# The accumulator's transposition moved from the start of the next block to the end of it, behind the transposition of the maxima

### What is the reference?

```python
xn = layernorm(x) * gamma + beta                     # x: (1, 4096, 256), fp32
q, k, v = split(einsum('bne,fe->bnf', xn, w_qkv))     # 16 heads of 16
sim = einsum('bhqd,bhkd->bhqk', q * 16 ** -0.5, k)    # causal mask
out = einsum('bhqk,bhkd->bhqd', softmax(sim), v)
x = layernorm(x + out)
h = silu(x @ w1.T * s1) * (x @ w2.T * s2)             # 1024 wide, ternary weights
h = gelu(h @ h1.T * h1s); h = gelu(h @ h2.T * h2s)
x = layernorm(x + h @ w3.T * w3_s)
```

### Which lines change?

For B of 2 and more, `acc` of block B - 2 is put behind `maxT` of block B, in step START[B] - 2, and `out` of block B - 2 in the step after it. Before, `acc` of block B - 1 stood in step START[B] + 1 and its `out` in START[B] + 2. The last two blocks keep their places.

```diff
             last.setdefault(START[B] - MAX_AHEAD, []).append(("neg", B))
-            after.setdefault(START[B] + 1, []).append(("acc", B - 1))
-            last.setdefault(START[B] + 2, []).append(("out", B - 1))
+            if B >= 2:
+                after.setdefault(START[B] - MAX_AHEAD + 1, []).append(("acc", B - 2))
+                last.setdefault(START[B] - MAX_AHEAD + 2, []).append(("out", B - 2))
+        after.setdefault(START[NB - 1] + 1, []).append(("acc", NB - 2))
+        last.setdefault(START[NB - 1] + 2, []).append(("out", NB - 2))
```

### What did one profiled run look like?

How to read it: one execution, slowest core, us unless ns; L and a number is a source line. 1 busy time by engine, 2 the same in 40 slices (tenths; PEclk the granted TensorE clock), 3 DMA queues, 4 the chain that set the end, 5 groups by cost and what they waited for, 6 DMA issues and landing times. The chain is left out here.

```text
span 2327.6 us, 40091 instructions
## 1 busy us (share of the span) xinstructions
PE 2293.5 (99%) x15394; PEld 1408.4 (61%) x15394; DVE 1736.7 (75%) x3755; ACT 1598.4 (69%) x3019; POOL 204.3 (9%) x236
## 2 busy tenths in 40 slices
PE   8999999999999999999999999999899999999998
PEld 4555555555555455555554555554588888888887
DVE  8899998988889887888978889895335444554543
ACT  4677887888989887889878888999523322332332
POOL 3211101011000101000010210001000000000000
PEclk9999999999999999999999999999899999999999
DMA  3110001100000200000021000205400000000000
GB/s 100 28 28 17 4 19 42 35 19 20 19 19 1 57 24 15 20 19 19 1 56 29 22 9 17 74 1 200 147 1 10 1 10 10 10 1 10 10 1 19
DMA packets 38994, 66.47 MB, mean 29 GB/s; under 512 B 9360, under 2 KB 19472, under 8 KB 37392
## 3 DMA queue, kind: packets, MB, share of 16 engines
q1 hardware_dynamic: 35136, 52.35, 8.2%
q0 software_dynamic: 3664, 11.53, 1.6%
HBM read 28.20 MB, written 4.19 MB: 14 GB/s over the span
## 5 line engine op out<-in xcount | busy, mean ns | idle before, releaser
L689 ACT ACTIVATE PR<-bank 128x512 f32<-128x512 f32 (+1 forms) x2176 | 1096.6, 592 | 83.1 <-PE bank L983 74.7
L778 DVE TENSOR_REDUCE pm<-bank 128x1 f32<-128x512 f32 x1493 | 954.4, 683 | 154.0 <-PE bank L957 135.3
L1000 PE MATMUL bank<-PR,V 128*17 128x512 f32 (+3 forms) x4608 | 553.4, 562 | 1.2 <-ACT PR L689 0.9
L1355 PE MATMUL bank<-e_hid,e_h_sb 128*128 128x512 f32 x2048 | 477.7, 395 | 0.0
L978 PE MATMUL bank<-MR,ones 64*128 64x512 f32 (+3 forms) x2304 | 464.3, 384 | 2.5 <-ACT qk_sb L657 0.9
L1355 PEld LDWEIGHTS bank<-e_hid,e_h_sb 128*128 128x128 f32 x2048 | 385.2, 188 | 91.2
L1173 ACT ACTIVATE e_tmp<-bank,e_s_sb 128x512 f32<-128x512 f32 x128 | 88.2, 689 | 341.7 <-PE bank L1355 341.4
L978 PEld LDWEIGHTS bank<-MR,ones 64*128 64x128 f32 x2304 | 236.7, 185 | 75.3 <-ACT PR L689 34.9
L781 DVE CUSTOM_DVE_ANT_0 bank<-bank,below 128x256 f32<-128x256 f32 (+3 forms) x512 | 237.1, 520 | 27.1 <-PE bank L957 25.3
L1296 DVE CAST e_hid<-e_tmp 128x512 fp32r<-128x512 f32 x128 | 54.4, 425 | 258.4 <-ACT e_tmp L1173 258.4
L957 PE MATMUL bank<-KA,QX 64*128 64x512 f32 (+2 forms) x992 | 242.0, 442 | 2.0 <-DVE pm L778 0.4
(11 more groups left out here) (121 smaller groups left out, 1750.8 us busy)
## 6 DMA issues: line engine op xcount, KB each, us to landing
xnT<-in_h_dram SPq DMA_DIRECT2D x8, 1024.0 KB, 5.1
e_h_sb<-in_h_dram POOLq DMA_DIRECT2D x2, 4096.0 KB, 20.0
KA<-qk_hi SPq DMA_DIRECT2D x88, 64.0 KB, 2.3
KA<-qk_lo SPq DMA_DIRECT2D x88, 64.0 KB, 2.2
QX<-qk_hi SPq DMA_DIRECT2D x80, 64.0 KB, 2.3
QX<-qk_lo SPq DMA_DIRECT2D x80, 64.0 KB, 2.3
xres<-in_x_dram SPq DMA_DIRECT2D x8, 512.0 KB, 7.9
out_dram<-e_y SPq DMA_DIRECT2D x7, 512.0 KB, 2.9
```

What stands on the lines that cost most here:

```text
L689: act.activation(PR[:, s % NPB, h, off:QB], ring_bank("score", s, h)[:, off:QB], ACT.Exp).then_inc(exp_done, 1)
L778: dve.reduce_max(pm[:, B % 2, i, a, p, 1 + c:2 + c], bank[:, :], AX.X).then_inc(mx_done, 1)
L1000: last = pe.matmul(ACC[32 * h:32 * h + VW, q:QB], V[:, v_tile(B, tile), GH * (B // NJ % 2) + h, :], PR[:, s % NPB, h, at:at + QB - q], sta ...
L1355: last = pe.matmul(RING[(4 + n) % NR][:, :], w[:, c, P * o:P * (o + 1)], hid[:, (T + layer) % 2, part, c, :], start=(c == 0 and part == 0) ...
```

### How long did it take before?

| | |
|---|---|
| median of 3 runs | 2329.83 us (2328.8 to 2331.21) |
| profiled execution | 2329.17 us, its span 2327.6 us |
| PE busy | 2293.5 us (99%) |
| DVE busy | 1736.7 us (75%) |
| ACT busy | 1598.4 us (69%) |
| POOL busy | 204.3 us (9%) |
| `acc` transpositions (L1009) | 128, from 72.9 to 1645.4 us |
| `maxT` transpositions (L965) | 128, from 28.9 to 1575.0 us |
| relays (L674) | 299 |

### What happened to the run time?

About level: a run takes 0.27% less time than it did.

| | before | after |
|---|---|---|
| median, 10 runs each | 2329.66 us | 2323.99 us |
| lowest to highest | 2328.11 to 2331.21 us | 2322.24 to 2325.19 us |
| span of the profiled execution | 2327.6 us | 2321.3 us |
| relays | 299 | 321 |
| ScalarE busy | 1598.4 us | 1607.4 us |

The ratio is 0.9973, with a 95% interval of 0.9965 to 0.9981: faster by 5.7 us, twice the 2.8 us forecast and inside the range. All of it lies ahead of the feed-forward part, whose first matmul starts 5.97 us earlier in the trace (at 1653.53 before, at 1647.56 after). A change within 0.2% had been given the largest chance (0.44); a gain of over 0.2%, as measured, had been given 0.36.

What follows compares the result with a forecast made beforehand. TensorE was taken as the bound in attention, busy 99% of the span. From 2329.8 us, 1.6 us for the move and 1 us more were taken off, giving 2327 us, range 2319 to 2335.

Steps and rivals of the forecast that it cites:

- TensorE sets the pace, and moved work counts where it goes: Attention: TensorE busy 99% of the span; 27 of 30 moved groups leave a full-width step, giving back 0.59 us each, 15.9 us.
- Four more in one row take 0.53 us, so the move is worth 1.6 us: Behind the maxima's transpositions: four more cost about 0.5 us, 27 x 0.53 = 14.3 us; net TensorE gain about 1.6 us.
- The copy of the sums on ScalarE costs what it gave elsewhere: ScalarE, before 3.40 us of exponentials: the moved 0.40 us copy costs at full weight what it gave where ScalarE had gaps.
- A new relay frees a bank earlier: Freed steps: the first unit behind the product becomes relayed, which frees a bank earlier; no size of its own.
- The way to the other side, VectorE and ScalarE starved in the diagonal steps: Diagonal steps: starved 0.5 us longer, 27 blocks lose 0.4 us each, 10.8 us, giving 2339 us; slower by over 0.2%: 0.20.

### Why was the prediction right in direction and half as large as the gain?

The main cause of the 5.7 us is what the list now has side by side. Four transpositions between a product (exponentials times V) and a unit (scores of a later block, for its maxima) hold TensorE for 0.59 us (799.75 to 800.34 in the kernel before); directly behind the four of the maxima they hold it for 0.44 us. Of the 30 moved groups of four 27 went to another kind of neighbour: 27 x 0.15 = 4.0 us. The second cause is a side effect: 22 more units are relayed (ScalarE copies one of their two PSUM banks), and the step behind each is 0.10 us shorter, 2.2 us. Together 6.2 us; the trace has 5.97 us up to the feed-forward part. Counted step by step without the first 21 steps, the move gave 14.69 - 11.43 = 3.26 us and the relays 2.37 us. With the accumulator's transpositions moved and the relays held as before, the kernel took 2326.24 us, beside 2329.91 us for the kernel before in the same session.

- **TensorE sets the pace, and moved work counts where it goes.** Right. In a step that was left the time fell by the 0.59 us that had been there, and it rose by 0.44 us where they went, in nearly every block.
- **Four more in one row take 0.53 us, so the move is worth 1.6 us.** This is the term that was mis-sized: it was 0.44 us, and the move is worth 4.0 us. The reason given, that the switch to and from the units is paid once, was right, but the price still held the switch to the units: the 0.53 us had been read from the maxima's set in a block where it stood behind the projection of q and k, and it ran to the start of the unit. The line ahead of that set in the kernel before:

```profile
789.75 1.98 PE L918 MATMUL bank<-xnT,wg 128*128 128x512 f32 x4
```

  Single starts show what a lone group pays: the first transposition is followed by the second after 165 ns, those by the next after 109 ns, and the last by the unit after 203 ns. So 4 x 109 = 436 ns are the work, and 56 + 94 = 150 ns are the way in and out. The set that stands in one row with another pays them no second time, and the sum had to be made with 0.44 us. With the transpositions put one step earlier, 13 of them behind the projection of V cost 0.42 to 0.44 us each, and 14 alone behind a product 0.58 to 0.59 us. That settles that the neighbour makes the price, not the place in the block or the time since the accumulator was copied.
- **What the way in and out is.** The Trainium skill, "TensorEngine Tiling (Array Packing)", section "Key Properties", says that a change of the tiling mode drains TensorE. The trace agrees in kind, with those 150 ns: projection, maxima and accumulator use all 128 rows and columns, the product 17 columns, the units 64 rows. The units also differ from the rest in number format (fp32r for fp32), but the format alone is not paid for. The product is fp32 like the transpositions, and the way in behind it is there. And in the feed-forward part of the kernel before, fp32 transpositions stand seven times between fp32r matmuls that use all 128 rows and columns:

```profile
1731.70 0.87 PE L1355 MATMUL bank<-e_hid,e_h_sb 128*128 128x512 f32 x3
1732.41 1.04 PE L1319 MATMUL bank<-ident,e_y 128*128 128x128 f32 x8
1733.20 0.61 PE L1370 MATMUL bank<-QX,e_hid 128*128 128x256 f32 x3
```

  There the second transposition follows the first after 108 to 109 ns, not 165 ns, and the eight take 0.79 us to the next matmul (1732.41 to 1733.20), less than 8 x 109 ns. So what is paid for goes with the rows and columns in use.
- **The copy of the sums on ScalarE costs what it gave elsewhere.** Too dear. In the block read beforehand ScalarE is idle for 0.25 us right behind the copy, at 790.25, still waiting for scores. Beyond the 0.44 us only the three longest blocks of their groups paid more, some 0.14 us each, and got 0.10 us back one step later.
- **A new relay frees a bank earlier.** Right, but not given a price of its own: the sum held 1 us more than the move's 1.6 us, worked out from nothing. It was 0.10 us for each of 22. It is a matter of banks, though, and not of the transpositions having left. With the 22 relays added and all else as before the kernel took 2329.52 us, beside 2329.91 us: no gain. With the same relays and an estimate that hands the next unit the relayed bank it took 2326.69 us, beside 2329.89 us, and 21 steps became 0.10 us shorter.
- **The way to the other side, VectorE and ScalarE starved in the diagonal steps.** This did not come. VectorE did wait 3.05 us there instead of 2.62 us, but that cost TensorE nothing more: the two steps behind changed by -0.51 us and +0.14 us in sum over 25 blocks. What was given back came elsewhere, in single steps. In the third step of three blocks a unit took 0.24 us more, since its second bank was now one whose scores ScalarE had yet to exponentiate, where before it had been one that VectorE was reducing. The weights for that second half, first in the kernel before and then in the changed one:

```profile
722.18 0.18 PEld L957 LDWEIGHTS bank<-KB,QX 64*128 64x128 f32 x1 [0.23 <-DVE pm L778]
...
718.38 0.18 PEld L960 LDWEIGHTS bank<-KB,QX 64*128 64x128 f32 x1 [0.49 <-ACT PR L692]
```

### What carries over to other kernels?

Where TensorE's queue is the bound, put short groups of the same kind of matmul in one row: the price of a group is its work plus a way in and out, here 436 + 150 ns, and the second part is saved by a neighbour that uses the array's rows and columns in the same way. Price such a group from the distances of single starts, and check beside whom the measured one stood. When a list is reordered, also compare what is worked out from it (here relays and banks): more than a third of the gain came from there, and the same 22 relays were worth 2.2 us or nothing by the choice of one bank.

### What did the runs show of the hardware that was not expected?

- A group of four fp32 transpositions of 128x128 costs 0.587 us between a product and a unit and 0.433 us behind the projection of V (medians of 14 and 13 steps with the transpositions one step earlier, each within 0.02 us), and 0.44 us behind other transpositions (median of 25 steps of the changed kernel).
- A change of number format alone, from fp32r to fp32 with all 128 rows and columns in use, showed no such way in: 108 to 109 ns from the first start to the second in seven places, against 165 ns behind the product with its 17 columns.
- GpSimd's order seems to hold TensorE up although GpSimd is busy only 9% of the span. With the transpositions and the scaling of the output (`out`) one step earlier, two short operations that waited for VectorE stood ahead of a mask that the product needs, and the step with that product became 0.45 to 0.50 us longer in 17 blocks. The lines of the trace show the order and the wait; the scaling alone was not moved.
